# Rows of a unit's output scaled, transposed and stored one unit later, and the first block's routing placed behind its gate products

**Profiler page.** How to read it: one execution, slowest core, us unless ns; L and a number is a source line. 1 busy time by engine, 2 the same in 40 slices (tenths; PEclk the granted TensorE clock), 3 DMA queues, 4 the chain that set the end, 5 groups by cost and what they waited for, 6 DMA issues and landing times.

```text
span 1223.0 us, 21526 instructions; the slowest of 8 cores (1197.8 to 1223.0 us)
## 1 busy us (share of the span) xinstructions
PE 1012.3 (83%) x4822; PEld 437.1 (36%) x4822; DVE 613.4 (50%) x1259; ACT 537.9 (44%) x1128; POOL 224.8 (18%) x271
## 2 busy tenths in 40 slices
PE   1598986789878977899868989997399999969983
PEld 1233333434333433343323433343144444424431
DVE  2314773643466346652675512114277777646762
ACT  3235344443543434354322111124277677747772
POOL 6000000000000000001023443014044332312221
PEclk9999997899999989999878999998699999989996
DMA  9996133412331242314533999978889967655744
GB/s 211 162 200 110 44 78 83 87 42 60 78 78 44 69 112 64 67 36 84 107 78 100 274 323 226 256 193 134 142 139 192 167 117 135 122 100 96 133 73 64
DMA packets 164301, 149.26 MB, mean 122 GB/s; under 512 B 119580, under 2 KB 131916, under 8 KB 164144
## 3 DMA queue, kind: packets, MB, share of 16 engines
q0 software_dynamic: 40624, 84.55, 37.3%
q1 hardware_dynamic: 120960, 53.76, 20.2%
q10 hardware_dynamic: 2592, 9.44, 2.4%
HBM read 111.58 MB, written 44.93 MB: 128 GB/s over the span
## 4 chain that ended last, share of the span: by engine, by line
PE 49%; DMA 13%; issue 12%; ACT 12%; DVE 10%; POOL 1%; DVEq 1%; SPq 1%; ACTq 0%; POOLq 0%; another core or an unknown queue 0%
PE pb L453 35%; PE pb L1625 13%; DMA s_xr<-x_tm 5%; ACT s_hT L1709 3%; DMA out<-zpad 2%; DMA s_xgT<-s_xg 2%; DMA s_xg<-xn_d,s_list 2%; ACT s_z L1733 2%; DVE s_L L982 2%; DMA out<-s_xr 1%; DVE s_W L1107 1%; PE pb L458 1%; SPq L467 1%; ACT s_sq L1113 1%; DVEq L135 1%
## 5 line engine op out<-in xcount | busy, mean ns | idle before, releaser
L1625 PE MATMUL pb<-s_we,s_xgT 128*128 x624 | 148.7, 394 | 37.2 <-DMA s_xgT<-s_xg 19.1
L453 PE MATMUL pb<-s_wv,s_xnT 128*128 128x512 bf16 x576 | 147.0, 404 | 23.2 <-ACT s_L L975 9.3
L1625 PE MATMUL pb<-s_we,s_hT 128*128 x624 | 149.7, 383 | 0.0
L453 PE MATMUL pb<-s_wo,s_ogl 128*128 128x512 bf16 x576 | 133.8, 387 | 9.1 <-issue 3.5
L453 PE MATMUL pb<-s_wg,s_xnT 128*128 128x512 bf16 x576 | 130.1, 383 | 5.5 <-DVE s_wb L964 5.3
L1107 DVE SCALAR_TENSOR_TENSOR s_W<-s_W,s_eb,pb 128x512 bf16<-128x512 bf16 x144 | 100.9, 742 | 51.6 <-PE pb L453 50.2
L1709 ACT ACTIVATE s_hT<-pb,s_gbs 128x128 bf16<-128x128 bf16 x312 | 116.4, 458 | 5.2 <-PE pb L458 3.9
L1745 POOL DMA_INDIRECT out<-s_y,s_list x39 | 61.7, 1582 | 255.5 <-DVE s_rf L1670 185.1
L1625 PEld LDWEIGHTS pb<-s_we,s_xgT 128*128 128x128 bf16 x624 | 61.7, 100 | 115.9 <-issue 57.2
L1733 ACT ACTIVATE s_z<-pb,s_rf 128x512 bf16<-128x512 f32 x78 | 56.4, 773 | 99.2 <-DVE s_rf L1670 93.1
L1113 ACT ACTIVATE s_sq<-pb 128x512 bf16<-128x512 f32 x72 | 42.9, 596 | 125.1 <-PE pb L453 86.6
(11 more groups left out here) (181 smaller groups left out, 1295.3 us busy)
## 6 DMA issues: line engine op xcount, KB each, us to landing
s_we<-W POOLq DMA_DIRECT2D x64, 256.0 KB, 19.8
s_xr<-x_tm ACTq DMA_DIRECT2D x18, 512.0 KB, 7.4
out<-s_xr SPq DMA_DIRECT2D x18, 512.0 KB
s_ogl<-og_d SPq DMA_DIRECT2D x16, 512.0 KB
s_x<-x_tm POOLq DMA_DIRECT2D x12, 512.0 KB, 6.0
og_d<-s_ogT POOLq DMA_DIRECT2D x12, 512.0 KB
s_wg<-Wg POOLq DMA_DIRECT2D x4, 1024.0 KB, 40.8
s_wv<-Wv POOLq DMA_DIRECT2D x4, 1024.0 KB, 67.3
```

Of the source, the lines that this page charges most:

```text
L453: lambda e: e.matmul(out=out, lhsT=lhsT, rhs=rhs, start=start, stop=stop),
L1625: t = P.emit("tensor", lambda e, dc=dc: e.matmul(out=ps, lhsT=lhs[:, dc, :], rhs=P.window("tensor", e, ("w", s, hf), s_we[layer][dc], 512) ...
```

**Timings so far.**

| | before |
|---|---|
| median of 3 runs | 1229.83 us (1229.48 to 1233.1) |
| profiled execution, its own time | 1224.82 us |
| its span, slowest core (core 2) | 1223.0 us |
| spans of cores 0, 2, 4, 6 (they run block 0) | 1219.8, 1223.0, 1218.2, 1214.0 us |
| spans of cores 1, 3, 5, 7 | 1217.8, 1215.3, 1199.2, 1197.8 us |
| TensorE busy (core 2) | 1012.3 us, 83% |
| VectorE busy | 613.4 us, 50% |
| ScalarE busy | 537.9 us, 44% |
| GpSimd busy | 224.8 us, 18% |

**Reference program.**

```python
q, k, v = xn @ Wq, xn @ Wk, xn @ Wv            # 4 heads, 256 / 256 / 512 wide
g = log_sigmoid(xn @ Wgk1 @ Wgk2 + bgk2) / 16
def step(S, (qb, kb, vb, bb)):                 # scan over chunks, bb = cumsum(g)
    o = tril(qb*exp(bb)*scale @ (kb*exp(-bb)).T) @ vb + (qb*exp(bb)*scale) @ S
    S = S * exp(b_last) + (kb*exp(b_last - bb)).T @ vb
    return S, o
o = o * rsqrt(mean(o*o, -1) + 1e-5) * rms_w    # per head
out_attn = (o * silu(xn @ Wg)) @ Wo
# ffn: scores = xn @ gate_W; top 2 of 4 experts, softmax of their scores as weights;
# expert: layernorm(relu(layernorm(xn @ W1 + b1)) @ W2 + b2); then + xn
```

**Patch.**

`gla_end` keeps the two ScalarE operations for the inverse root. The scalings, the DMA transposes and the store go into a new function `gla_out`. Finished units are put in a list, and `flush` calls `gla_out` for them: in the middle of the next unit, behind its q and k products and the gates of the unit after; in a block's gate products, behind the first two; and at the end of the last block. At the end of the branch and of the last unit `gla_out` is called at once. In the first block, `m_route(0)` is placed behind the gate products.

```diff
--- before.py
+++ after.py
@@ -1120,6 +1120,14 @@
         silu_free[(h, c)] = kv
         rotO.done(ka, kv)
 
+    rs_tok = {}
+    late = []
+
+    def flush():
+
+        while late:
+            gla_out(late.pop(0))
+
     def gla_end(u):
         par = u % 2
         nt = TILES[u // 4]
@@ -1128,12 +1136,17 @@
               wait=[(sc, sc.n)])
         t = A(lambda e: e.activation(out=s_ssq[:, par, 1, 0:nt], in_=s_ssq[:, par, 1, 0:nt],
                                      func=ACT.Exp, scale=-0.5), wait=[t])
-        kv = (ve, ve.n)
+        rs_tok[u] = [t, (ve, ve.n)]
+
+    def gla_out(u):
+
+        par = u % 2
+        nt = TILES[u // 4]
         for c in range(nt):
             k = V(lambda e, c=c: e.tensor_scalar(
                 out=s_og[par][:, c, :], in0=s_og[par][:, c, :],
                 scalar1=s_ssq[:, par, 1, c:c + 1], scalar2=None, op0=ALU.mult),
-                wait=[t, kv] if c == 0 else [])
+                wait=rs_tok[u] if c == 0 else [])
         og_tok[u] = k
         for hf in range(nt // 2):
             tt = sdma(s_ogT[par][:, 2 * hf:2 * hf + 2, :, :].rearrange("p a b n -> p (a b) n"),
@@ -1178,9 +1191,11 @@
         merge(g[:4], rest[:2])
         for f in nxt:
             f()
+        flush()
         merge(g[4:], rest[2:])
         if u % 4:
             gla_end(u - 1)
+            late.append(u - 1)
 
 
     d_wo = [mksem(f"d_wo{i}") for i in range(4)]
@@ -1430,7 +1445,9 @@
             m_load(BASE[b + 1] + 1)
         gg = [lambda h=h, i=i: groupG(b, h, i) for h in range(H) for i in range(TILES[b])]
         n = max(len(gg) * 11 // 16, min(len(gg), len(steps)))
-        merge(gg[:n], steps)
+        merge(gg[:2], [])
+        flush()
+        merge(gg[2:n], steps)
         merge(gg[n:], [])
         G_te[0] = (te, te.n)
 
@@ -1466,6 +1483,8 @@
             if h == 0 and b + 1 < NB and TILES[b + 1] == 4:
                 m_load(t0 + 2)
                 m_load(t0 + 3)
+        if b == NB - 1:
+            flush()
 
     def f_put():
 
@@ -1522,11 +1541,12 @@
             W_tok[kc] = t
         m_gk1(0)
         gates(0)
+        block_G(0, [])
         m_route(0)
-        block_G(0, [])
         block_units(0)
         block_G(1, gla_list(H - 1))
         gla_end(H - 1)
+        gla_out(H - 1)
 
     P.branch(earlier, first_block)
     P.meet([(te, te.n), (ve, ve.n), (sc, sc.n)])
@@ -1534,6 +1554,7 @@
     for b in range(2, NB):
         block_G(b, gla_list(4 * b - 1))
         gla_end(4 * b - 1)
+        late.append(4 * b - 1)
         block_units(b)
     u = NB * H - 1
     load_ogl(2)
@@ -1544,6 +1565,7 @@
                                            lambda q=q: wo_half(q, 1))]
     merge(first, gla_list(u))
     gla_end(u)
+    gla_out(u)
     att_done = [gla_te[u], (ve, ve.n), (sc, sc.n), (d_oT[0], d_oT[0].n),
                 (d_oT[1], d_oT[1].n), ogst_tok[u - 1], ogst_tok[u]]
 
```

**Effect.** Change in run time: -1.4%.

| | before | after |
|---|---|---|
| median of 4 runs | 1229.65 us | 1211.34 us |
| ratio, 95% interval | | 0.9863 [0.9834, 0.9892] |
| profiled execution, its own time | 1224.82 us | 1210.35 us |
| span of core 2 | 1223.0 us | 1207.8 us |
| spans of cores 0, 4, 6 | 1219.8, 1218.2, 1214.0 us | 1208.2, 1205.1, 1207.3 us |

The change made the kernel 1.4% faster. On core 2, 13.85 of the 15.2 us that the profile shows lie before the last q product, in the attention stage; what follows, the Wo and expert stages above all, took 578.5 us before and 577.1 us after. In a few executions of the runs further down the cores of one die show a lower granted clock and the time is some per cent longer; the medians count them and the ratios leave them out.

What follows compares the result with a forecast made beforehand. The prediction took TensorE, busy 83% of the span, to bound the stage with the change. Its terms, -22 - 4 + 8 + 2 = -16 us, turned 1229.8 into about 1214 us, between 1201 and 1230.

Steps and rivals of the forecast that it cites:

- a sum of -16: The prediction's total for the kernel in us: -22 - 4 + 8 + 2, taking 1229.8 to about 1214.
- waits for q: TensorE's 30.4 us in 8 waits for the next unit's q product; the change was to take 22 us away.
- the chain: At a block boundary: a 1.28 us table load behind the silu, then the root, then 1.15 us of scalings.
- Routing behind the gate products: In the first block: to save about 4 of TensorE's 5.3 us wait for routing, on the even cores alone.
- The late scalings: Behind the gate scans, ahead of the state updates: 25 us of VectorE time, a third, 8 us, seen by TensorE.
- The odd cores: At 1217.8 us, close behind the slowest at 1223.0, without the routing gain: 2 us less of it counts.

**Why the forecast came out right, and which of its terms did not.**

The main cause: the scalings of a finished unit wait for ScalarE's inverse root, and standing first in VectorE's order they made the next unit's q product wait too, and TensorE with it. With the scalings put back ahead of the q product, and only transposes and store late, the kernel took 1.0036 of before; with the same scalings there but by a constant, free of the root, 0.9885. So it is above all the wait, and not the order of the DMAs. The work of the scalings ahead of q has a smaller part: at the place where TensorE waited 4.28 us for q it waited 1.85 us with the constant scalings ahead and 1.00 us with the whole change. Their part in the time of the kernel is not shown: the whole change gave 0.9863 [0.9834, 0.9892] and the constant 0.9885 [0.9861, 0.9909], which overlap. The Trainium skill says in "PSUM — Partial Sum Buffer", section "Engine vs sequencer instructions", that VectorE's queue is strictly first in, first out; the trace agrees: VectorE took up the q product at 348.30 us, right behind the scalings for which it had idled 2.26 us, though TensorE had been waiting for it.

The forecast was 1214 us from a sum of -16; measured were 1211.3 us and -18.3. Term by term:

- TensorE was to lose 22 of its 30.4 us of waits for q. The mechanism was right, the size wrong: 11.9 us went (30.4 to 18.5). The rest is other work of VectorE ahead of q, which stays: 7.47 of 8.57 us behind the token lists of the last block, 5.38 of 8.05 us behind layer norm in the two-tile block.
- At a block boundary the chain was to be seen whole: table load, root, scalings. This reading failed twice. The place that was read is the end of the branch, where the changed kernel still scales at once; the 1.28 us load and the 1.15 us of scalings are there after the change too. And at the three block ends where the change delays the scalings, VectorE's idle time, 28.7 of the 37.3 us, was hardly a loss. The line of before at one of them:

```profile
297.32 3.62 PE L453 MATMUL pb<-s_xnT,s_wk 128*128 128x512 bf16 x16
```

  TensorE goes from the q to the k products there without a wait, though VectorE emptied q only from 297.44 us on. Making only the block ends late gave 0.9997 of before [0.9971, 1.0022]. In that run the stretch from the last q product of a block to the first of the next was 2.0 to 3.0 us shorter than before at each of them, and the unit behind it 1.1 to 1.9 us longer. Making only the scalings inside the blocks late gave 0.9902 [0.9872, 0.9932]: most of the gain is made there, where VectorE's other 8.6 us of idle time lie, in 4 places. Behind three of these TensorE waited for q, 8.05, 4.28 and 4.25 us; behind the fourth, at 643.45 us, it did not wait.
- Routing behind the gate products was to save 4 us. It saved nothing that can be told: moved alone, 0.9979 [0.9955, 1.0003]. Before, core 2 waited 5.3 us for the routing, but cores 0, 4 and 6 waited for the gate weights Wg at the same time; after, core 2 waited 11.4 us for Wg, and the first gate product began at 48.75 in place of 48.95 us.
- The late scalings were to cost 8 us, a third of 25, through the state. The direction was right: the wait for the state grew by 6.5 us, from 13.9 to 20.4. With the scalings left out it was 14.6 us and the stage 4.0 us shorter on core 2, so 4 us is the price that one trace shows; the ratio of that run, 0.9856 [0.9804, 0.9909], can't tell this from nothing. (The 25 us are 72 scalings of 348 ns, in 20 units and not 18; 64 of them, 22 us, went late.)
- The odd cores lack the routing gain, which was to cost 2 us. They did not set the time: their spans after were 1181.5 to 1193.4 us, those of the even cores 1205.1 to 1208.2.
- Not in the sum: the clock. Behind two waits of 4.3 us the granted clock had been 0.56; with waits of 1.0 us it stayed at 1.00, which gives back 1.35 us at each. The Trainium skill, "TensorE: Matmul & The Clock Gate", Part 1, says that the gate passes half the pulses or all by how busy TensorE has recently been; the trace agrees in two levels, 1.00 behind waits of 1.0 us and 0.50 behind one of 7.5 us; the 0.56 lies between them, nearer to the half, and 8 matmuls took 3.24 us at it and 1.89 us at 1.00.

So that the sum came near is in part luck: it had too much for the q waits and the routing, too much for the price, and nothing for the clock and for TensorE's other waits. Its terms as measured (-11.9 for q, +6.5 for the state, -2.7 for the clock) make -8.1 us, where core 2 gained 13.85 us up to the last q product. TensorE's waits for the products of k (10.0 to 7.7 us), the gates (9.3 to 6.4) and the squares of the output (8.1 to 5.3) fell by 8.0 us together and those for v rose by 3.8 (8.5 to 12.3), which brings it to -12.3; why they moved is not shown. The sizes of the terms are not settled to better than some microseconds: on core 2, from the first q product to the last, the scalings late inside the blocks alone gave 13.0 us, at the block ends alone 1.8 and the whole change 15.9 us, each against the kernel with only the routing moved (562.7 us).

**What to carry to other kernels.**

An instruction that waits for another engine belongs in an in-order queue behind the work that is already ready; here, delaying four scalings by half a unit was worth 1.4%, and taking away their wait alone 1.2%. Idle time of an engine says nothing by itself: 28.7 us of VectorE's wait for the root gave nothing that shows when they were removed alone, and where the other 8.6 us lie most of the gain was made. What tells the two apart in the timeline is a wait of TensorE at the same place: there was none at the first three places, and one at three of the other four. Before a wait is counted as a saving, look for the next condition on the same instruction: behind the routing stood a weight load that ended at the same time.

**What the runs showed that was not expected.**

A wait of 4.28 us on TensorE cost 5.6 us: the eight matmuls behind it took 3.24 us at a granted clock of 0.56, against 1.89 us at 1.00. Where waits of 7.5 to 8.6 us stayed (at 606.9 us after, 619.1 us before), the clock behind them was 0.50 after and 0.51 before. And at the three block ends a table load of 1.28 us on ScalarE, at the end of some 9.55 us in which VectorE stood idle, cost no time that the runs show.
